# Gate, update and first queries and keys of a half moved ahead of the end of the output-map loop; turned scores nine steps behind the scores

## The diff under test

The expert choice of half 0 moves to earlier iterations (turn at 17, select at 18, turn hm at 23, update at 24). The turn now takes the residual sum x and not the normalized xf; the mean is taken out of the weights `fw` once, and the inverse deviation multiplies the projections. x2 of half 0 is normalized and turned tile by tile inside the loop, and its first query-key product stands at iteration 29. The second query-key product, select(1) and the rest of half 1 move into steps of the second loop. LAG goes from 11 to 9, the head groups of half 0's keys come in one row, the last four placements are split in two pairs, `sum_rows` and `centre_rows` move into the second loop, placements are copied out one per step, and the `keep_busy` calls are dealt out anew. The diff, cut:

```diff
+LATE_LO = 2 * H0 - 2
...
-LAG = 11
-GROUP_TURNS = ((0, 0), (0, 1), (0, 2), (1, 0), (1, 1), (0, 3), (1, 2), (1, 3))
+LAG = 9
+GROUP_TURNS = ((0, 0), (0, 1), (0, 2), (0, 3), (1, 0), (1, 1), (1, 2), (1, 3))
...
-        X2_HOMES, QK_HOMES, V_HOMES = (3, 0), (4, 5, 1), (7, 0)
+        X2_PARTS = ((3, 0, 1), (2, 1, 1), (1, 2, 2))
+        X1_HOMES, HM_HOMES, UPDATE_HOMES, QK_HOMES, V_HOMES = (0, 7), (0, 7), ((1, 5), (1, 7)), (4, 7, 5), (0, 0)
+        def x2_part(n):
+            home, t0, tiles = X2_PARTS[n]
+            return home, slice(t0 * P, (t0 + tiles) * P), bank[home][:, 0:KD * tiles * P].rearrange("p (k n) -> p k n", k=KD)
+        def x2_parts_of(X):
+            return 2 + X
...
-            return LO_BY_POOL[i // H0][i % 4]
+            return LO_BY_POOL[i // H0][i % 4] if i < LATE_LO else 0
...
-            rstd(2, 0, half_tiles(0))
+                if i == 28:
+                    for t in range(TPH):
+                        rstd(2, t, slice(t, t + 1))
             rstd(1, 1, half_tiles(1))
-            rstd(2, 1, half_tiles(1))
+            rstd(2, 2, half_tiles(1))
...
-                for k in range(KD):
-                    mm = pe.matmul(bank_n[:, 0:W0], ones_pp[:, :], fprod[:, k, :], start=k == 0, stop=k == KD - 1)
+                for i, rows in enumerate((fprod, fw)):
+                    for k in range(KD):
+                        mm = pe.matmul(bank_n[:, i * W0:(i + 1) * W0], ones_pp[:, :], rows[:, k, :], start=k == 0, stop=k == KD - 1)
                 mm.then_inc(fsum_done, 1)
...
             def turn_x1(X):
-                take(0)
-                pe.wait_ge(x1_ready, TPH * (X + 1))
-                turn(xf, TPH * X, TPH, 0).then_inc(x1T_done, 1)
-                last_read[0] = (x1T_ready, X + 1)
+                take(X1_HOMES[X])
+                pe.wait_ge(res_ready, X + 1)
+                turn(x, TPH * X, TPH, X1_HOMES[X]).then_inc(x1T_done, 1)
+                last_read[X1_HOMES[X]] = (x1T_ready, X + 1)
 
...
             def update(X):
-                take(1)
                 pe.wait_ge(update_in, 32)
                 pe.wait_ge(hmT_ready, X + 1)
                 for t in range(TPH):
-                    mm = pe.matmul(by_k(1)[:, t, :], hmT[:, t * P:(t + 1) * P], down0[:, :], start=True, stop=True)
-                mm.then_inc(up_done, 1)
-                last_read[1] = (r2_ready, TPH * (X + 1))
-            def turn_x2(X):
-                home = X2_HOMES[X]
+                    take(UPDATE_HOMES[X][t])
+                    pe.matmul(bank[UPDATE_HOMES[X][t]][:, 0:D], hmT[:, t * P:(t + 1) * P], down0[:, :], start=True, stop=True).then_inc(up_done, 1)
+                    last_read[UPDATE_HOMES[X][t]] = (r2_ready, TPH * X + t + 1)
+            def turn_x2(n):
+                home, t0, tiles = X2_PARTS[n]
                 take(home)
-                pe.wait_ge(x2_ready, TPH * (X + 1))
-                turn(xf, TPH * X, TPH, home).then_inc(x2T_done, 1)
-                last_read[home] = (x2T_lo_ready, X + 1)
+                pe.wait_ge(x2_ready, t0 + tiles)
+                turn(xf, t0, tiles, home).then_inc(x2T_done, 1)
+                last_read[home] = (x2T_lo_ready, n + 1)
...
             def keep_busy(n, home):
 
                 take(home)
+                pe.wait_ge(den_ready, len(NORM_SETS))
...
-                if i == 19:
+                if i == 17:
                     turn_x1(0)
-                if i == 20:
+                if i == 18:
+                    keep_busy(4, 5)
                     select(0)
-                if i == 26:
+                if i == 23:
+                    keep_busy(5, 5)
                     turn_hm(0)
-                if i == 27:
+                if i == 24:
                     update(0)
-            turn_x2(0)
-            keep_busy(BUSY, 5)
-            query_key(0)
+                if i == 28:
+                    turn_x2(0)
+                    turn_x2(1)
+                if i == 29:
+                    keep_busy(4, 5)
+                    query_key(0)
+            place_quad(0)
             turn_x1(1)
-            query_key(1)
-            select(1)
-            place_quad(0)
             for u in range(US + LAG + 8):
...
+                if u == 0:
+                    select(1)
                 if u == 1:
-                    value(0)
-                if u == 2:
+                    query_key(1)
+                if u == 3:
+                    place_quad(QUAD)
+                if u == 4:
                     turn_hm(1)
-                if u == 3:
+                if u == 5:
                     update(1)
-                    place_quad(QUAD)
-                if u == 6:
-                    turn_x2(1)
-                if u == 7:
+                if 6 <= u <= 9:
+                    value_part(0, u - 6)
+                if u == 9:
+                    turn_x2(2)
+                if u == 11:
                     query_key(2)
                 if u in BUSY_AT:
                     keep_busy(*BUSY_AT[u])
-                if u == 9:
-                    place_quad(2 * QUAD)
-                if 10 <= u <= 13:
-                    value_part(1, u - 10)
+                if u == 13:
+                    place_quad(2 * QUAD, QUAD // 2)
+                if u == 19:
+                    place_quad(2 * QUAD + QUAD // 2, QUAD // 2)
+                if 14 <= u <= 17:
+                    value_part(1, u - 14)
                 if u == 37:
                     out_project(0)
-                if u == 41:
+                if u == 40:
                     turn_x3(0)
-                if u == 42:
                     attention_residual()
                     last_read[4], last_read[6] = (p_ready, US - 1), (p_ready, US)
-                if u == 43:
+                if u == 41:
...
-                if i in (21, 24, 25):
-                    sum_rows((21, 24, 25).index(i))
-                if i in (23, 27, 28):
-                    centre_rows((23, 27, 28).index(i))
-                if i == 19:
+                if i == 17:
                     x1T_out(0)
-                if i == 20:
+                if i == 18:
                     squares(0)
-                if i == 22:
                     gate_exp(0)
-                if i == 26:
+                if i == 21:
                     hmT_out(0)
             x2T_out(0)
+            x2T_out(1)
+            qk_out(0)
+            placed_out(0)
             x1T_out(1)
-            qk_out(0)
+            placed_out(1)
+            placed_out(2)
             squares(1)
+            placed_out(3)
+            gate_exp(1)
             qk_out(1)
-            for n in range(4):
-                placed_out(n)
-                if n == 2:
-                    gate_exp(1)
             for u in range(US + LAG + 8):
...
-                if u == 1:
+                if u in (3, 4, 5, 6):
+                    placed_out(u + 1)
+                if u == 4:
                     hmT_out(1)
-                if u == 3:
-                    placed_out(4)
-                    placed_out(5)
-                if u == 4:
+                if u == 9:
+                    x2T_out(2)
+                if u == 10:
                     value_out(0)
-                    placed_out(6)
-                    placed_out(7)
+                if u == 11:
+                    qk_out(2)
+                if u in (13, 14):
+                    placed_out(u - 5)
+                if u in (19, 20):
+                    placed_out(u - 9)
+                if u == 18:
+                    value_out(1)
                 if u == 6:
-                    x2T_out(1)
+                    sum_rows(0)
+                    sum_rows(1)
                 if u == 7:
-                    qk_out(2)
-                if 9 <= u <= 12:
-                    placed_out(u - 1)
-                if u == 14:
-                    value_out(1)
+                    sum_rows(2)
+                    centre_rows(0)
+                if u == 8:
+                    centre_rows(1)
+                    centre_rows(2)
                 if u == US + LAG:
...
-                dve.tensor_tensor(pr[:, :, :], by_k(1)[:, :, 0:W0], over_tiles(fconst[:, :], TPH), ALU.subtract).then_inc(pr_ready, 1)
-                dve.wait_ge(pr_ready, X + 1)
+                dve.wait_ge(rstd_ready[1], X + 1)
+                for t in range(TPH):
+                    T_ = TPH * X + t
+                    dve.scalar_tensor_tensor(out=pr[:, t, :], in0=by_k(1)[:, t, 0:W0], scalar=ln[1]["rstd"][:, T_:T_ + 1], in1=fconst[:, :],
+                                             op0=ALU.mult, op1=ALU.subtract).then_inc(pr_ready, 1)
+                dve.wait_ge(pr_ready, TPH * (X + 1))
...
             def add_update(X):
 
-                dve.wait_ge(up_done, X + 1)
                 dve.wait_ge(ssq_ready, TPH * (X + 1))
                 for t in range(TPH):
                     T_ = TPH * X + t
-                    dve.scalar_tensor_tensor(out=xf[:, T_, :], in0=xf[:, T_, :], scalar=keep[:, t:t + 1], in1=by_k(1)[:, t, :],
```

(108 more changed lines are left out.)

## The program it belongs to

```python
x = L0_attn_hidden_states                        # (4, 512, 256)
x = _layernorm(x + _L0_attn_ref(...))            # linear attention, 16 heads
x = _layernorm(x + _L0_ffn_ref(...))             # 8 experts, the one of the greatest gate
x = _layernorm(x + _L1_attn_ref(...))            # softmax attention, 16 heads of 16
x = _layernorm(x + _L1_ffn_ref(...))             # 8 experts, top 2, with a low-rank path

def _L0_ffn_ref(x, ...):
    x_diff = x[:, None] - select_mean_diff[None, :, None]
    x_diff = x_diff / norm(x_diff)
    score = (einsum('nds,bntd->bnts', select_weight, x_diff) ** 2).sum(-1)
    gate = sigmoid(imp_slope * (score - imp_center))
    sel_scale, sel_idx = gate.max(axis=1)[..., None], gate.argmax(axis=1)
    mod_x = einsum('btdh,btd->bth', lora_update[sel_idx], x - debias_w[sel_idx])
    degen_up = einsum('btdh,bth->btd', lora_degen[sel_idx], mod_x)
    return (1.0 - sel_scale) * x + sel_scale * (bias_w[sel_idx] + degen_up)

def _L1_attn_ref(x, Wq, Wk, Wv, Wo, bo):
    weights = softmax(q @ k.T / sqrt(16))        # per head
    return (weights @ v) @ Wo + bo
```

## Baseline

| | us |
|---|---|
| time, median of 3 runs (range) | 187.54 (187.42 to 188.31) |
| the profiled execution's own time | 187.4 |
| its span on the slowest core (all cores) | 185.6 (182.0 to 185.6) |
| TensorE matmuls busy | 162.4 (88%) |
| VectorE busy | 121.7 (66%) |
| ScalarE busy | 100.7 (54%) |
| GpSimd busy | 49.0 (26%) |

### Its profile

The page is one execution under the profiler, slowest core; times in us unless marked ns, Lnnn a source line. Parts: engine busy times, 40 slices in busy tenths (PEclk is TensorE's granted clock), DMA queues, the critical chain, the costliest instruction groups (busy, mean ns, idle before and its releaser), DMA issues.

```text
span 185.6 us, 3440 instructions; the slowest of 8 cores (182.0 to 185.6 us)
## 1 busy us (share of the span) xinstructions
PE 162.4 (88%) x1183; PEld 129.7 (70%) x1183; DVE 121.7 (66%) x310; ACT 100.7 (54%) x246; POOL 49.0 (26%) x57
## 2 busy tenths in 40 slices
PE   7839998999998999997894886998899899899981
PEld 5627888997886889886793775765675555557860
DVE  0046995775688758669385556868557999346772
ACT  2044645787785876664545116453278877872220
POOL 2000966699301321256535110022000000010111
PEclk9975999999999999999799999999999999999999
DMA  6889985280000000000000000000000000000001
GB/s 178 232 280 213 282 283 174 106 348 7 0 0 0 4 0 0 4 0 0 2 5 0 0 0 0 4 0 4 0 5 2 2 5 7 2 4 0 0 4 57
DMA packets 5717, 10.26 MB, mean 55 GB/s; under 512 B 1852, under 2 KB 3268, under 8 KB 5572
## 3 DMA queue, kind: packets, MB, share of 16 engines
q1 hardware_dynamic: 5412, 8.99, 15.5%
q10 hardware_dynamic: 288, 1.05, 2.1%
HBM read 9.71 MB, written 0.26 MB: 54 GB/s over the span
## 4 chain that ended last, share of the span: by engine, by line
PE 63%; DVE 16%; issue 7%; ACT 5%; DMA 5%; POOL 1%; SPq 0%; POOLq 0%; DVEq 0%; ACTq 0%
PE bank L482 12%; PE bank L543 7%; DMA xT<-in_xT 5%; PE bank L675 4%; PE bank L513 4%; DVE nmax L1398 4%; PE bank L713 3%; PE bank L448 3%; PE bank L729 3%; PE bank L454 2%; PE bank L451 2%; PE bank L778 2%; PE bank L498 2%; PE bank L465 2%; PE bank L700 2%
## 5 line engine op out<-in xcount | busy, mean ns | idle before, releaser
L1398 DVE TENSOR_REDUCE nmax<-bank 128x2 f32<-128x512 f32 x32 | 21.7, 688 | 5.0 <-PE bank L675 4.6
L383 POOL TENSOR_TENSOR ln_rstd<-ln_mv,half 128x2 f32<-128x2 f32 (+1 forms) x8 | 5.0, 625 | 74.3 <-DVE ln_mv L1321 74.3
L1053 ACT ACTIVATE probs<-bank 128x512 f32<-128x512 f32 x32 | 18.3, 595 | 3.2 <-PE bank L700 2.8
L950 ACT ACTIVATE eq<-bank,bq_neg 128x256 f32<-128x256 f32 x32 | 15.1, 473 | 8.6 <-PE bank L482 7.9
L482 PE MATMUL bank<-xT_hi,wq_lo 128*128 128x256 f32 x64 | 19.5, 304 | 0.0
L1260 DVE SCALAR_TENSOR_TENSOR sq<-bank,bq,eq 128x256 f32<-128x256 f32 x32 | 15.2, 480 | 5.1 <-ACT eq L954 5.1
L482 PE MATMUL bank<-xT_lo,wq_hi 128*128 128x256 f32 x64 | 17.8, 278 | 0.0
L482 PE MATMUL bank<-xT_hi,wq_hi 128*128 128x256 f32 x64 | 17.8, 278 | 0.0
L1284 DVE TENSOR_TENSOR sq<-sq,bank 128x256 f32<-128x256 f32 x32 | 12.6, 408 | 7.8 <-PE bank L527 7.8
L675 PE MATMUL bank<-ks,qs 48*128 48x256 f32 x64 | 14.3, 321 | 2.2 <-DVE nmax L1398 1.3
L675 PEld LDWEIGHTS bank<-ks,qs 48*128 48x128 f32 x64 | 8.9, 185 | 9.2 <-issue 6.7
(11 more groups left out here) (231 smaller groups left out, 438.9 us busy)
## 6 DMA issues: line engine op xcount, KB each, us to landing
sq<-in_wqT SPq DMA_DIRECT2D x4, 512.0 KB, 11.0
wo<-in_woT SPq DMA_DIRECT2D x1, 2048.0 KB, 16.7
raw<-in_wqkv SPq DMA_DIRECT2D x1, 768.0 KB, 5.4
raw<-in_win SPq DMA_DIRECT2D x1, 648.0 KB, 6.7
sq<-in_wkT ACTq DMA_DIRECT2D x1, 512.0 KB, 3.6
xT<-in_xT SPq DMA_DIRECT2D x2, 256.0 KB, 8.7
sq<-in_wvT ACTq DMA_DIRECT2D x1, 512.0 KB, 9.5
x<-in_x SPq DMA_DIRECT2D x1, 512.0 KB, 7.9
```

The costliest lines, as they stand in the source:

```text
L950: act.activation(eq[:, i % EXP_RING, :], bank[query_home(i)][:, 0:TH], ACT.Relu, bias=bq_neg[:, h:h + 1], scale=-1.0).then_inc(eq_capped, 1)
L1053: act.activation(probs[:, u % PROBS, :], bank_st[u % 2][:, :], ACT.Exp, scale=SCALE1).then_inc(p_ready, 1)
L1398: dve.tensor_reduce(nmax[:, u // 4, :, u % 4], bank_s[u % 2][:, :].rearrange("p (t n) -> p t n", t=TPH), AX.X, ALU.max, negate=True).then_ ...
```

## Measured

The changed kernel took 198.53 us (median of 4 executions, 196.07 to 207.01) against 187.48 us (186.07 to 188.31, also 4) for the kernel before. The profiled execution took 196.07 us; the spans of its cores run from 188.4 to 194.2 us, where before they ran from 182.0 to 185.6.

A forecast was written before the change was run, and what follows sets the result against it. The prediction took a serial chain for half 0 to bound the kernel where the change acts, and nearly full engines after it. Its terms, -7 + 2.7 - 1 + 1, gave about -4.3 us: 183.3 us, range 180 to 187.5.

The forecast's parts named there:

- The chain for half 0 gets shorter, and the first score comes 7 us earlier near 109 us: Handover from first loop to scores: update some 4 us earlier, first score near 109 us, 7 us earlier.
- The moved work returns 2.7 us: In the score steps: the second query-key product (1.67) and select (2.15 at clock near 0.77) add back about 2.7 us.
- The shorter lag takes 1 us off the tail: At the tail: two more turned scores run beside scores and two steps go, saving about 1 us.
- More keep-busy matmuls and split copies cost 1 us: Added keep-busy matmuls and the split copies were to cost about 1 us.
- A slower kernel, by a clock lost in the first loop and by waits for the shift of the maxima: First loop ends 3 us later, steps take 3 us more, about 189 us; slower by over 0.5% had chance 0.11.

## Review

### Why the prediction was wrong

Forecast were 183.3 us and a range of 180 to 187.5; measured were 198.53 us, a ratio of 1.0509 (1.0386 to 1.0632).

The main cause of the measured outcome is the lag of nine between scores and turned scores. With the lag of eleven put back and all else of the change kept (the calls of the end stand two steps later with it), the kernel took 200.93 us where the change took 210.59 in the same session, and the kernel before 201.65; another session gave a ratio to the kernel before of 1.0014 (0.9911 to 1.0117). The kernel before with its lag cut to nine, its end calls two steps earlier and one filler call in another bank took 208.58 us against 201.65. The chip of these runs held many cores at a granted clock of 0.81; on the cores that it did not hold, called undisturbed here, the lag of nine cost 8.8 us in the new order and 7.2 us in the old. The lag acts in two ways. At a whole clock the group of score steps 24 to 27 takes 4.61 us and not 3.62 with TensorE equally busy, and the waits behind it are up to 1.3 us for VectorE and up to 0.7 us for ScalarE. And TensorE's granted clock falls to 1.2 GHz from about 142 us on; the mean over the span was 0.917 to 0.953 on the cores after and 0.967 to 0.985 before. Filler matmuls put into that stretch brought the mean to 0.97 to 1.00 and undisturbed cores from 193.3 us (in another session) to 187.1 us, though they are 29 matmuls more. So on undisturbed cores most of the loss is the clock, lost where TensorE stood idle, and the rest the waits.

Step by step:

- **The chain for half 0 gets shorter, and the first score comes 7 us earlier near 109 us: right in kind, too small in size.** On core 1 it came 10.2 us earlier, at 105.84, and over all cores 8.3 us earlier (medians 112.9 and 104.6). The update started 7.1 us earlier and not 4, and the clock in the first loop, 0.77 in 88 to 92 us before, was 1.00.
- **The moved work returns 2.7 us: mis-sized.** Even without the lag's effect most of the gain is given back. At a whole clock, steps 0 to 15 took 28.7 us with the lag of eleven put back and 26.7 us before, 2.0 us more. Steps 16 to 23 took 10.3 and 7.4 us, 2.9 us more: the value product and the last placements of half 1, which stood at steps 9 to 13 before, had moved to steps 13 to 19, and the forecast gave them no price; no run put them back, so that these 2.9 us are theirs is read from the places and not tested. Half of these 2.9 us is step 19, which lasts 3.0 and not 1.5 us, as the placements wait for the value's copy and the next scores for the placements'. Steps 24 to 31 took the same. The end behind the last score step took 1.5 us more. So 6.4 us come back of 8.3, and the best core with the lag of eleven (clock 0.999) ended at 180.2 us where the best before (0.985) ended at 182.0. Over all undisturbed cores no clear gain is left: 184.3 to 184.5 us against 184.7 to 184.9; five of the six undisturbed cores of one traced execution lost clock behind step 19, where the kernel before kept it on all eight.
- **The shorter lag takes 1 us off the tail: this is the step that failed.** It counted two steps fewer at the end, and took for granted that step times do not hang on the lag. In fact the lag fixes which calls share a step, and at nine the steps got longer. The cost was 9.7 us in the new order and 6.9 us in the old. The tail did not even shrink: from the start of the last score step to that of the last turned one it took 13.6 us on core 4 after, part of it at half clock, and 10.1 us before.
- **More keep-busy matmuls and split copies cost 1 us: not measured by itself.** The keep-busy matmuls were counted as work alone. Above step 12 the change has none, before it had two at step 14, and in those steps the clock was lost. That the few there were held the clock was not tried.
- **A slower kernel, by a clock lost in the first loop and by waits for the shift of the maxima,** was named as the strongest rival: "the turned scores at lag 9 wait for the maxima's shift". That wait is real but small (1.2 us in two times on core 1); the idle clock was put in the first loop and came in the second; and with 11% for slower by over 0.5%, and 189 us as its time, both were set too low. The line in the windows before that should have warned was the one with TensorE busy 3.72 and VectorE 3.79 of 4.00 us: where two engines are that full, a shift of one call against another has little slack to hide in.

On core 1 the clock was 0.50, 0.93, 0.63 and then 1.00 in the windows from 148 to 164 us, and 0.72 behind them: not one fall and one return. The Trainium skill, "TensorE: Matmul & The Clock Gate", section "HAM oscillation", describes a kernel that waits for DMA on every tile and so pays for the slow clock again and again; the trace agrees in the repeated falls, while most of the waits here were for VectorE and ScalarE.

The gap at step 19, the two waits around the late placements, was the strongest rival as the cause of the loss, as seven of eight cores lost their clock just behind it. Taking it out alone, by placing four steps earlier, left undisturbed cores at 191.6 us (193.3 with it, in another session), and the time 5.9 us above the kernel before where the change's was 8.9 us above; taking it out beside the lag of eleven gave 202.54 against 200.93 us. So it has at most a third of the loss. It can start one: with the lag of eleven one core fell to 0.51 just behind it and ended 11.1 us after a neighbour that kept its clock, 2.0 us of them from before its first score. But it is not what brings the clock down again and again.

What stays open: how much of the lag's cost comes from the context and the turn of the maxima sharing a step, and how much from the shift's DMA, which TensorE waited for by 0.7 us on core 6 in a traced execution of the change and not at all on three cores with the lag of eleven. That the two share a step is no cost everywhere: they first meet at step 13, and the first 16 steps take 28.7 us at a whole clock with either lag. A lag of ten or twelve was not tried.

### What to carry to other kernels

In a software pipeline that interleaves several four-step patterns in in-order engines, the lag between two streams is not only a depth: it sets which calls fall into one step. Before changing it, lay the steps of one group side by side for each engine and look for two long calls that now meet. Give every call that changes its step a price, not only those that enter the loop. And where the clock of TensorE falls behind idle time, price a new wait of a microsecond by what it may do to the clock of the next ten, and read the granted clock of every core before believing a busy share.

### What was not expected of the hardware

- Two cores of one die ran the same program in the same execution in 180.2 and 191.3 us, with mean granted clocks of 0.999 and 0.926: behind the same two waits of 0.8 and 1.1 us after step 19 the one kept its clock and the other lost it for over 16 us.
- No long idle time stood ahead of the fall to 1.2 GHz on core 1 after the change: TensorE was busy for 2.83 of the 4 us from 136 to 140 us, and its longest wait there was 1.2 us.
- A third level of 0.81 held most cores for most of the kernel in the two sessions of the experiments, and there the kernel before took 200.25 and 201.65 us against 187.48 us in the executions of the result. It held single pairs of cores: in one execution cores 0 and 1, while cores 2 and 3 of the same die stood at 1.00.
